# Gate of a feed-forward layer: logits computed as rows of 512 tokens and turned, mixing weights turned and spread by selector products

**Profiler page.** The page is one execution under the profiler, slowest core; times in us unless marked ns, Lnnn a source line. Parts: engine busy times, 40 slices in busy tenths (PEclk is TensorE's granted clock), DMA queues, the critical chain, the costliest instruction groups (busy, mean ns, idle before and its releaser), DMA issues.

```text
span 748.6 us, 12458 instructions
## 1 busy us (share of the span) xinstructions
PE 683.1 (91%) x4626; PEld 537.3 (72%) x4626; DVE 497.8 (67%) x932; ACT 317.0 (42%) x741; POOL 330.2 (44%) x463
## 2 busy tenths in 40 slices
PE   6999889999999888687999999999979999999993
PEld 5866567876676645365788777878858888888883
DVE  5578678531144899997688888872366565656656
ACT  4665526222313745234667777770232222222220
POOL 4335418210101785633556766652244455445521
PEclk9999999999799999999999999999969999999998
DMA  7000006001003000000000000003011111111001
GB/s 265 1 2 3 2 26 256 1 1 43 1 1 80 3 17 1 2 1 0 1 1 1 2 1 1 1 2 106 1 42 40 46 43 43 53 53 43 1 1 56
DMA packets 10460, 23.28 MB, mean 31 GB/s; under 512 B 2081, under 2 KB 5218, under 8 KB 10018
## 3 DMA queue, kind: packets, MB, share of 16 engines
q1 hardware_dynamic: 10402, 22.50, 9.0%
HBM read 21.45 MB, written 1.05 MB: 30 GB/s over the span
## 4 chain that ended last, share of the span: by engine, by line
PE 75%; DVE 17%; ACT 3%; issue 2%; POOL 1%; DMA 1%; POOLq 0%; DVEq 0%; SPq 0%; ACTq 0%
PE psum L409 34%; PE psum L974 7%; DVE A L1357 7%; PE psum L983 4%; PE psum L444 4%; PE psum L996 4%; PE psum L467 3%; PE psum L769 2%; PE psum L518 2%; PE psum L560 1%; DVE A L1225 1%; PE psum L424 1%; PE psum L659 1%; DVE x_tok L1096 1%; PE psum L524 1%
## 5 line engine op out<-in xcount | busy, mean ns | idle before, releaser
L409 PE MATMUL psum<-parts 128*128 128x256 f32 (+2 forms) x1440 | 256.2, 337 | 12.2 <-DVE parts L1179 7.3
L409 PEld LDWEIGHTS psum<-parts 128*128 128x128 f32 (+1 forms) x1440 | 221.7, 194 | 41.2 <-DVE parts L1179 7.3
L1852 POOL TENSOR_SCALAR probs<-probs,row_rec 128x256 f32<-128x256 f32 x128 | 60.3, 484 | 59.5 <-DVE row_rec L1169 56.8
L1536 ACT ACTIVATE probs<-probs,neg_max 128x256 f32<-128x256 f32 x128 | 63.6, 500 | 47.7 <-DVE neg_max L1162 47.7
L1802 ACT ACTIVATE A<-psum 128x512 f32<-128x512 f32 x44 | 26.3, 598 | 129.7 <-PE psum L409 129.7
L1357 DVE TENSOR_TENSOR_SCAN A<-decay,psum 128x256 f32<-128x256 f32 x128 | 75.4, 661 | 3.5 <-PE psum L814 3.5
L1482 DVE TENSOR_TENSOR A<-A,psum 128x512 f32<-128x512 f32 x44 | 30.3, 688 | 70.3 <-PE psum L409 70.3
L1991 POOL CAST parts<-C 128x512 fp32r<-128x512 f32 (+1 forms) x44 | 31.1, 706 | 100.5 <-PE psum L409 90.2
L974 PE MATMUL psum<-C,A 128*128 128x256 f32 x256 | 70.2, 398 | 0.0
L1158 DVE TENSOR_TENSOR probs<-psum,ctxT 128x512 f32<-128x512 f32 x64 | 44.1, 689 | 21.1 <-PE psum L974 19.5
L1992 POOL TENSOR_TENSOR parts<-C,parts 128x512 fp32r<-128x512 f32 (+1 forms) x44 | 54.9, 1248 | 3.5
(11 more groups left out here) (218 smaller groups left out, 1223.2 us busy)
## 6 DMA issues: line engine op xcount, KB each, us to landing
C<-in_experts SPq DMA_DIRECT2D x22, 384.0 KB, 3.0
A<-in_w_o SPq DMA_DIRECT2D x1, 2048.0 KB, 12.4
x_tok<-in_x_tok SPq DMA_DIRECT2D x1, 1024.0 KB, 7.2
ctxT<-in_ctxT SPq DMA_DIRECT2D x1, 1024.0 KB, 10.4
out<-x_tok SPq DMA_DIRECT2D x8, 128.0 KB, 1.8
A<-in_w_uqT SPq DMA_DIRECT2D x1, 768.0 KB, 6.1
xT<-in_xT SPq DMA_DIRECT2D x2, 256.0 KB, 4.0
C<-in_wqk SPq DMA_DIRECT2D x1, 512.0 KB, 4.3
```

Of the source, the lines that this page charges most:

```text
L409: ins = mm(o, left[l], right[r], start=first and n == 0, stop=last and n == 2, skip_group_check=True)
L1536: last = af(slot, scores, ACT.Exp, bias=neg_max[:, u % RING[n], j:j + 1], accum_out=row_sum[:, u % RING[n], j:j + 1])
L1852: last = pool.tensor_scalar(pr, pr, row_rec[:, u % RING[n], j:j + 1], 1.0, ALU.mult, ALU.mult)
```

**Starting point.**

| | before |
|---|---|
| device time of the profiled execution | 750.47 us |
| span of its trace | 748.6 us |
| TensorE busy (PE) | 683.1 us, 91% of the span |
| VectorE / ScalarE / GpSimd busy (DVE / ACT / POOL) | 497.8 / 317.0 / 330.2 us |
| share of TensorE in the chain that ended last | 75% |
| one spreading product of `mixing` (L714, 16 instructions) in that chain | 1.02 us |
| one copy of 512 spread columns by ScalarE (L1658) | 0.60 us |

**Task.**

```python
def _L0_ffn_ref(x, U, V, W1, b1, W2, b2):
    B, S, D, K, R = (4, 256, 256, 8, 64)
    h = jax.nn.relu(jnp.einsum('bsd,de->bse', x, W1) + b1)
    alpha = jax.nn.softmax(jnp.einsum('bse,ek->bsk', h, W2) + b2, axis=-1)
    vx = jnp.einsum('krd,bsd->bskr', V, x)
    uvx = jnp.einsum('kdr,bskr->bskd', U, vx)
    out = jnp.einsum('bsk,bskd->bsd', alpha, uvx)
    return out
...
x = _layernorm(x + _L0_attn_ref(...))
x = _layernorm(x + _L0_xattn_ref(...))
x = _layernorm(x + _L0_ffn_ref(x, L0_ffn_U, L0_ffn_V, L0_ffn_W1, L0_ffn_b1, L0_ffn_W2, L0_ffn_b2), axis=-1)
x = _layernorm(x + _L1_attn_ref(...))
...
```

**Change tried.** The logits of a half become one row of 512 tokens for each of the eight weights: two products with the eight columns of `w2s` stationary. ScalarE copies them out with the bias, and after two of the six folds eight transposes turn them into columns per token. The softmax writes its weights into `pieces`, 32 columns a token tile, of which 24 are zero. After the last fold eight transposes turn those into rows, ScalarE copies the two halves into `alphaT`, and each spreading is one product of a constant 32-row selector with 512 columns. The selector comes in with a load of its own. ScalarE computes one exponential of a dummy value early, and the real one between the copies of the second and the third fold.

```diff
             def mixing(k):
                 c, half = k % 4, k // 4
-                pe.wait_ge(sem("f_alpha"), 1)
-                if k >= 2:
+                if k < 2:
+                    loaded(pe, "sel_k")
+                    pe.wait_ge(sem("f_alTs"), k + 1)
+                else:
                     pe.wait_ge(sem("f_bc_s"), k - 1)
-                for i in range(4):
-                    for j in range(2):
-                        at = 8 * (4 * half + i) + 2 * c + j
-                        last = mm(bank[6 + k % 2][64 * j:64 * j + 64, i * P:(i + 1) * P],
-                                  small[:, 5, at:at + 1].broadcast_to([P, 64]), ident[:, :],
-                                  start=True, stop=True, skip_group_check=True)
-                last.then_inc(sem("f_bc"), 1)
+                mm(bank[6 + k % 2][:, :], sel_k[:, c, :], alphaT[:, half * HALF:(half + 1) * HALF],
+                   start=True, stop=True).then_inc(sem("f_bc"), 1)
...
             def logits(half):
                 pe.wait_ge(sem("f_hT"), 2 * (half + 1))
-                for i in range(4 * half, 4 * half + 4):
-                    o = bank[4][:, 8 * i:8 * i + 8]
-                    for c in range(DC):
-                        mm(o, h1T[c][:, i * P:(i + 1) * P], w2s[:, c, :], start=(c == 0), stop=False)
-                    last = mm(o, rows[0:1, 264:264 + P], rows[0:1, 0:8], start=False, stop=True)
-                return last
+                for c in range(DC):
+                    last = mm(bank[4 + half][0:8, :], w2s[:, c, :], h1T[c][:, half * HALF:(half + 1) * HALF],
+                              start=(c == 0), stop=(c == DC - 1))
+                last.then_inc(sem("f_lgT"), 1)
+
+            def logits_by_token():
+                pe.wait_ge(sem("f_lgb"), 2)
+                for i in range(NT):
+                    last = pe.transpose(bank[4][:, 8 * i:8 * i + 8], logitsT[i // 4][:, (i % 4) * P:(i % 4 + 1) * P],
+                                        ident[0:8, 0:8])
+                last.then_inc(sem("f_lg"), 1)
+
+            def weights_by_head():
+                pe.wait_ge(sem("f_alpha"), 1)
+                pe.wait_ge(sem("fold_out"), 6)
+                for i in range(NT):
+                    last = pe.transpose(bank[6 + i // 4][0:PAD, (i % 4) * P:(i % 4 + 1) * P], pieces[:, i, 0:PAD],
+                                        ident[:, :])
+                last.then_inc(sem("f_alT"), 1)
...
-            logits(1).then_inc(sem("f_lg"), 1)
+            logits(1)
             loaded(pe, "w_uqT", "w_ukT", "w_uvT", "w_o")
-            for f in range(6):
+            for f in range(2):
                 fold(f)
-            pe.wait_ge(sem("fold_out"), 6)
+            logits_by_token()
+            for f in range(2, 6):
+                fold(f)
+            weights_by_head()
             for k in range(8):
                 mixing(k)
...
# ScalarE
+            def logits_out(half):
+                act.wait_ge(sem("f_lgT"), half + 1)
+                af(logitsT[half], bank[4 + half][0:8, :], ACT.Identity, bias=vecs[0:8, 3, 0:1]).then_inc(sem("f_lgb"), 1)
...
+                logits_out(half)
+            af(small[:, 1, 127:128], vecs[:, 0, 0:1], ACT.Exp)
+            def weights():
+                act.wait_ge(sem("f_sub"), 1)
+                af(small[:, 1, 0:64], small[:, 0, 0:64], ACT.Exp).then_inc(sem("f_e"), 1)
             for f in range(6):
                 act.wait_ge(sem("fold"), f + 1)
...
+                if f == 1:
+                    weights()
+            act.wait_ge(sem("f_alT"), 1)
+            for half in range(2):
+                af(alphaT[:, half * HALF:(half + 1) * HALF], bank[6 + half][0:PAD, :], ACT.Copy).then_inc(sem("f_alTs"), 1)
...
# constants
+    sel_k = np.zeros((32, 4, 128), f)
+    for k in range(8):
+        sel_k[k, k // 2, 64 * (k % 2):64 * (k % 2 + 1)] = 1
```

More of the change, by code:

```diff
@@ L173, in build @@
         h1T = [view(C, at, [P, T]) for at in (0, 3584)]
+        logitsT = [view(C, at, [8, HALF]) for at in (3072, 4608)]
+        alphaT = view(A, 0, [PAD, T])
+        sel_k = view(A, 1024, [PAD, 4, P])
         bc_s = view(A, 2048, [P, 2, HALF])
@@ L237, in build @@
             "ld_latent": ("wqr_raw", "wqr_swp", "w_dq", "w_kvc", "w_kr", "tab_kc", "tab_ks", "iota4"),
+            "ld_sel": ("sel_k",),
             "ld_tabs": ("tab_qc", "tab_qs", "reset"),
@@ L373, in _ @@
             sp.wait_ge(sem("fin"), 2 * NT)
+            load("sel_k", sel_k)
             load("pinT", pinT)
@@ L1116, in _, with softmax_small @@
             fin_bank = lambda i: bank[6 + i % 2][:, 0:D]
-            def softmax_small(n, lg, w, e_row):
+            def softmax_small(n, lg, w, result):
                 sh = lambda r: small[:, r, 0:NT * w].rearrange("p (i w) -> p i w", w=w)
@@ L1126, in softmax_small @@
                 link(dve.reciprocal(small[:, 11, 16:24], small[:, 11, 8:16]))
-                return tt(sh(e_row), sh(1), bc(small[:, 11, 16:24], w, 2), ALU.mult)
+                return tt(result, sh(1), bc(small[:, 11, 16:24], w, 2), ALU.mult)
             def split(n, row):
@@ L1327, in _ @@
             dve.wait_ge(sem("f_lg"), 1)
-            softmax_small("f_", bank[4][:, 0:64].rearrange("p (i w) -> p i w", w=8), 8, 5
+            dve.wait_ge(sem("pad_k"), 1)
+            softmax_small("f_", bank[4][:, 0:64].rearrange("p (i w) -> p i w", w=8), 8, pieces[:, :, 0:8]
                           ).then_inc(sem("f_alpha"), 1)
@@ L1451, in _ @@
             dve.wait_ge(sem("m_lg"), 1)
-            link(softmax_small("m_", bank[3][:, 0:128].rearrange("p (i w) -> p i w", w=16), 16, 3))
+            link(softmax_small("m_", bank[3][:, 0:128].rearrange("p (i w) -> p i w", w=16), 16,
+                               small[:, 3, :].rearrange("p (i w) -> p i w", w=16)))
             sc3 = small[:, 3, :].rearrange("p (i w) -> p i w", w=16)
@@ L1635, in _ @@
             loaded(act, "vecs")
-            for k in range(4):
-                c, half = k % 2, k // 2
-                if k == 2:
-                    ln_out(1, 1)
[L1640 to L1644, removed]
+            def logits_out(half):
+                act.wait_ge(sem("f_lgT"), half + 1)
+                af(logitsT[half], bank[4 + half][0:8, :], ACT.Identity, bias=vecs[0:8, 3, 0:1]).then_inc(sem("f_lgb"), 1)
+            for half in range(2):
+                if half:
+                    ln_out(1, 1)
+                for c in range(DC):
+                    act.wait_ge(sem("f_h"), 2 * half + c + 1)
+                    af(h1T[c][:, half * HALF:(half + 1) * HALF], bank[6 * half + c][:, :], ACT.Relu,
+                       bias=vecs[:, 0, c:c + 1]).then_inc(sem("f_hT"), 1)
+                logits_out(half)
[3 more added lines that the diff above has]
+                af(small[:, 1, 0:64], small[:, 0, 0:64], ACT.Exp).then_inc(sem("f_e"), 1)
             for f in range(6):
@@ L1861, in _ @@
             link(pool.memset(minus_half[:, :], -0.5))
+            pool.memset(pieces[:, :, 8:PAD], 0.0).then_inc(sem("pad_k"), 1)
             for i in range(NT):
@@ L2046, in laid_out @@
     vecs[:, 1] = a["L1_attn_proj_in_b"].reshape(2, 128).T
+    vecs[:8, 3, 0] = a["L0_ffn_b2"]
     vecs[:, 2] = a["L1_attn_D_param"].reshape(2, 128).T
@@ L2057, in laid_out @@
     o["Cw2"] = cw.reshape(128, 2, 128)
+    sel_k = np.zeros((32, 4, 128), f)
+    for k in range(8):
+        sel_k[k, k // 2, 64 * (k % 2):64 * (k % 2 + 1)] = 1
+    o["sel_k"] = sel_k
     o["sel_e"] = np.tile(np.repeat(np.eye(16, dtype=f), 8, axis=1), (3, 1)).astype(np.uint16) * np.uint16(0x3F80)
```

**Outcome.** About level: a run takes 0.34% less time than it did.

The changed kernel takes 748.31 us (median of eight runs, 746.99 to 749.81) against 751.19 us before in the same comparison. The ratio is 0.9966, 95% interval 0.995 to 0.9983: 0.34% faster, some 2.9 us. One of the eight runs of the kernel before fell out of line at 1219.39 us; the ratio is that of the fast runs. Forecast were 744.6 us and a gain of 7.5; the time lies inside the range of 741.5 to 749.0, the gain is less than half of the forecast.

A forecast was written before the change was run, and what follows sets the result against it. TensorE was taken to bound the stretch from 150 to 216 us. Terms -4.1 - 1.7 - 2.6 - 1.2 - 0.8 + 2.4 = -8.0 us, taken as 7.5, gave 744.6 us, range 741.5 to 749.0.

The forecast's parts named there:

- The logits: Logits of both halves: two 512-column products per half, about 1.8 us instead of 3.2 and 4.5, save 4.1 us.
- The clock behind the logits: Final products and folds: if the clock holds, final products save 1.7 us, first folds up to 2.6, last folds 1.2.
- What was added in series: Added work: eight small transposes 0.6 us, eight full ones 1.1, one ScalarE copy with hand-over 0.7; 2.4 us in all.
- The spreading: Spreading products after the folds: from 1.02 to about 0.9 us a time, 0.8 us saved in all.
- If the clock now holds: Condition behind the new logits: no more falls to 0.50, so final products and folds save 1.7, 2.6 and 1.2 us.
- its strongest way to a slower kernel: 8-row results or 32 contracted rows count as little work; clock falls after logits and over spreading, about 756 us; slower 0.07.

**Why the gain was less than half of the forecast.**

With the same products padded by zeros to 128 rows, and nothing else changed but the memset of the zeros and a wait for it, neither happened: spreading and `out2` (the products that close the block) took 26.35 us together instead of 29.39 (in two traces of each, to 0.05 us), and the kernel 744.68 us (ratio to before 0.9913) instead of 748.31 (0.9966). That this meets the forecast of 744.6 is in part luck: the padded kernel pays 0.7 us for the memset, and in both its traces the next block ran without a fall of the clock, about which the forecast said nothing.

**The balance.** The terms of the forecast add up to 8.0 us, of which it took 7.5. Over two traces of each kernel, from the first logits to the first transposes of the next block's scan, the change saved 2.84 us on average. Of the 5.2 us that are missing, 0.8 is the spreading that saved nothing, 1.7 the fall of the clock in or behind it, 1.2 the logits and the clock behind them (8.4 instead of 9.6 us), 1.4 the start of the next block, and 0.1 what was added in series.

**The logits, right.** The prediction said that 512-column products in place of eight-column ones save 4.1 us. They take 1.81 and 1.88 us where the old ones took 3.2 and 4.5: 4.0 us saved. In a second trace of the kernel before the clock fell later, the old ones took 3.2 and 3.5, and the same products save 3.0.

**The clock behind the logits, right in the main, its size from one trace.** The prediction said that little streaming, not idling, had lowered the clock there, and that the final products and the folds get 1.7 + 2.6 + 1.2 us back. With the new logits the clock stood at 1.00 from 157 to 190 us. In the traces compared the final products went from 13.19 to 11.71 us, the first folds from 5.31 to 2.86 and the last from 4.91 to 3.68, 5.2 us in all. In the second trace of the kernel before the second fall lasted 6.6 us instead of some 10, and there the same term is 4.7 us; the forecast had read the larger size from the one trace it had. That no idling came before the fall holds for the first one, where TensorE was busy for 10.00 of 10.00 us ahead of it; ahead of the second one it had also waited for ScalarE, 0.8 us at a time. That it was the little streaming is not shown: the old logits also hold a product of one contracted row for each tile, and no run changed the one without the other.

**What was added in series, right.** Forecast 2.4 us; the two sets of transposes took 0.59 and 1.05 and the copy with its hand-over 0.73.

**The spreading, wrong.** It was forecast at about 0.9 us a time instead of 1.02, 0.8 us in all (eight times 0.12 are 0.96), without a source. That is the time of a 512-column product among others with 128 rows, eight of which took 6.87 us before; between products of 128 rows, one of 32 rows took 1.05, and nothing was saved: a whole spreading stretch lasted 17.09 us, and 17.06 with the old products at the same clock. With 128 rows a product took 0.86 and the low-rank product behind it 1.72 instead of 1.92; the stretch took 15.74. The Trainium skill, in the page TensorEngine Tiling (Array Packing), section Key Properties, says that changing the tiling mode, and not only the tile, drains TensorE. The traces agree with it: between operands of 32 and 128 rows the load path stands idle for 0.76 us, between two of 128 rows for 0.24. Ahead of the old products, 64 columns wide, it had also stood idle for 0.76 us, so the new ones did not add this wait: they failed to remove it.

**"If the clock now holds", wrong.** This is the step that failed. The prediction let the clock hold to the end of the block, and named the opposite only as its strongest way to a slower kernel: a fall after products with eight result rows or 32 contracted rows. Half of that came true. Behind products with eight result rows the clock stayed up: with them and the old spreading it stood at 1.00 from 182 to 206 us and the kernel took 743.86 us. With products that contract 32 rows it did not: in both traces of the changed kernel the clock fell once for over 3 us, under `out2` in one (12.30 us instead of 10.61), within the spreading in the other (a low-rank product of 3.54 us instead of 1.98), about 1.6 us each time. In two traces of the kernel before, two with the padded products and one with the new logits and the old spreading it fell in neither place, though the padded kernel has the same transposes and copies. Whether the fewer rows lower the clock, or the waits of the loads that the padding also removes, no run takes apart; the old products wait ahead of their first load too, and the clock held over them. With the old logits and the new spreading it fell for 10.2 us there, and the kernel took 759.24 us, slower than before; the gain is all in the logits and in the clock behind them. The Trainium skill, in the page TensorE: Matmul & The Clock Gate, section What's actually happening, puts the clock down to how busy TensorE has been. The traces do not agree if the busy time of the profile is meant: ahead of the first fall at the old logits TensorE was busy for 10.00 of 10.00 us, and over the 17.1 us of spreading it was busy for 15.7 with the old products, over which the clock held, and for 15.7 with those of 32 rows.

**What is left.** At the start of the next block the clock fell in both traces of the changed kernel, for some 7 us in one (its input projections took 5.78 us instead of 3.70) and some 3 us in the other. It fell for some 3 us in one of two traces of the kernel before and in the one with the new logits and the old spreading, for longer in the one with the old logits and the new spreading (5.92 us for the projections), and in neither of the two with the padded products. So it came in all three traces with 32-row products and in two of the five without. It does not need them; whether they make it more frequent or longer is open, and with it 1.4 us of the balance.

**What to carry to other kernels.**

Read the granted clock behind every stretch of narrow products, and count a change of their form by the stretch that follows, not only by their own time. A narrow operand is not narrow in the same way on each side: here the clock stayed up behind products of eight result rows with 512 columns streamed, and fell with 32 contracted rows, and zeros up to 128 rows gave 3.0 us back for a memset that cost 0.7. Take what a fall of the clock costs from more than one trace: the same fall lasted some 10 us in one and 6.6 us in the other. When half of a change pays and half costs, a run of each half shows it: here the half without the spreading took 743.86 us and the whole change 748.31.

**What was not expected of the hardware.**

Two engines seem to have got in each other's way. In the changed kernel the last step of the softmax writes 64 elements a partition and took 2.32 us, as long as a subtraction of GpSimd beside it; before, where GpSimd's subtraction came later, it had taken 0.23 us. It ended 0.8 us ahead of its reader, which waited for a copy of ScalarE by then, and cost nothing. In the padded kernel GpSimd's memset of the zeros did cost 0.7 us: VectorE's normalisation of four tiles beside it took 2.17 us instead of 1.41. The rows (start us, us, engine, line, operation, operands) are those of the changed kernel:

```profile
187.01 2.36 POOL L1910 TENSOR_TENSOR parts<-qk_fold,parts 96x1024 fp32r<-96x1024 f32 x1
187.13 2.32 DVE L1147 TENSOR_TENSOR pieces<-small 128x64 f32<-128x64 f32 x1
```
